# Three input loads instead of four, and pair 0 stored in two equal halves

**Trace summary.** One profiled execution on the slowest core, in us unless ns is written; L12 is line 12 of the kernel. 1 busy time (PEld: TensorE's weight loads), 2 busy tenths in 40 slices (PEclk: granted clock), 3 DMA queues, 4 the chain that ended last, 5 costly groups with the idle time before them and its releaser, 6 DMA issues.

```text
span 57.2 us, 228 instructions; the slowest of 8 cores (56.5 to 57.2 us)
## 1 busy us (share of the span) xinstructions
PE 6.8 (12%) x80; PEld 6.2 (11%) x80; DVE 35.4 (62%) x17; POOL 1.7 (3%) x5
## 2 busy tenths in 40 slices
PE   0030410099960000000000000000000000000000
PEld 0020400099950000000000000000000000000000
DVE  0009679999999999999999999999300000000000
POOL 1000001800000000000000000000000000000000
DMA  0696799999999999999999999999999999999940
GB/s 0 164 291 113 235 312 428 448 402 384 367 355 344 355 367 349 349 355 361 355 332 361 361 361 349 355 338 349 349 344 361 344 361 361 338 344 361 361 155 11
DMA packets 3024, 18.35 MB, mean 321 GB/s; under 512 B 336, under 2 KB 592, under 8 KB 1104
## 3 DMA queue, kind: packets, MB, share of 16 engines
q10 hardware_dynamic: 2448, 16.78, 82.5%
q1 hardware_dynamic: 576, 1.57, 10.5%
HBM read 1.57 MB, written 16.78 MB: 321 GB/s over the span
## 4 chain that ended last, share of the span: by engine, by line
DVE 54%; DMA 8%; DVEq 4%; PE 2%; SPq 1%; issue 0%
DVE products_sb L129 54%; DMA aw_sb<-aw_near 8%; DVEq L43 4%; PE ps_proj L116 2%; SPq L74 1%; SPq L73 1%
## 5 line engine op out<-in xcount | busy, mean ns | idle before, releaser
L129 DVE TENSOR_TENSOR products_sb<-ps_proj,head_sb 128x2048 f32<-128x2048 f32 (+2 forms) x17 | 35.4, 2155 | 5.1 <-PE ps_proj L116 5.1
L112 PE MATMUL ps_proj<-aw_sb,a_twice 64*128 64x64 f32 x48 | 5.4, 420 | 3.9 <-POOL a_twice L90 3.9
L112 PEld LDWEIGHTS ps_proj<-aw_sb,a_twice 64*128 64x128 f32 x48 | 5.2, 328 | 4.1 <-POOL a_twice L90 4.1
L90 POOL COPY a_twice<-aw_sb 128x1536 f32<-128x1536 f32 x1 | 1.5, 1462 | 9.4 <-DMA aw_sb<-aw_far 9.4
L116 PE MATMUL ps_proj<-aw_sb 64*64 64x64 f32 x24 | 0.9, 320 | 2.2 <-DMA aw_sb<-aw_near 2.2
L116 PEld LDWEIGHTS ps_proj<-aw_sb 64*64 64x64 f32 x24 | 0.7, 216 | 2.4 <-DMA aw_sb<-aw_near 2.4
L116 PE MATMUL ps_proj<-head_sb 64*64 64x64 f32 x8 | 0.5, 339 | 3.8 <-DMA head_sb<-head 3.8
L116 PEld LDWEIGHTS ps_proj<-head_sb 64*64 64x64 f32 x8 | 0.3, 203 | 3.8 <-DMA head_sb<-head 3.8
L157 POOL MEMSET const-float32-0.0<- 128x1 f32 x1 | 0.1, 98 | 0.2 <-issue 0.2
L157 POOL MEMSET const-bfloat16-1.0<- 128x1 bf16 x1 | 0.1, 101 | 0.0
L157 POOL MEMSET const-uint8-127<- 128x1 uint8 x1 | 0.1, 101 | 0.0
## 6 DMA issues: line engine op xcount, KB each, us to landing
products<-products_sb ACTq DMA_DIRECT2D x15, 1024.0 KB, 11.2
aw_sb<-aw_far SPq DMA_DIRECT2D x1, 768.0 KB, 7.7
products<-products_sb ACTq DMA_DIRECT2D x1, 768.0 KB, 5.9
head_sb<-b_rest SPq DMA_DIRECT2D x1, 384.0 KB, 3.7
products<-products_sb ACTq DMA_DIRECT2D x1, 256.0 KB, 5.6
head_sb<-head SPq DMA_DIRECT2D x1, 192.0 KB, 3.0
aw_sb<-aw_near SPq DMA_DIRECT2D x1, 192.0 KB, 4.8
```

The source lines that it names most:

```text
L90: nc.gpsimd.tensor_copy(a_twice[:, :, :, :], once.to_broadcast([P, PAIRS - FAR, 2, ROWS])).then_inc(a_doubled, 1)
L112: last = nc.tensor.matmul(ps_proj[:, q, h, k * E:(k + 1) * E], both, w, start=True, stop=True)
L129: nc.vector.tensor_tensor(products[:, a:z].rearrange("p (h g e) -> p h g e", h=2, e=E), proj.to_broadcast(shape), b.to_broadcast(shape), A ...
```

**Starting point.**

| | before |
|---|---|
| median of 3 runs | 59.05 us (59.01 to 59.49) |
| the profiled execution | 59.03 us; span 57.2 us on the slowest core (56.5 to 57.2) |
| TensorE, VectorE, GpSimd busy | 6.8, 35.4, 1.7 us |
| store queue (q10) | 16.78 MB, 2448 packets, 82.5% of 16 engines' span |
| load queue (q1) | 1.57 MB, 576 packets, 10.5% |
| HBM over the span | 321 GB/s |

**Task.**

```python
proj = jnp.einsum('bfe,fde->bfd', inputs_A, W)          # A: (512, 32, 64), W: (32, 64, 64)
p = proj[:, :, None, :] * inputs_B[:, None, :, :]       # B: (512, 32, 64)
return p.reshape(B_, F_ * F_, E_)                       # (512, 1024, 64), float32
```

**Change tried.**

`head` takes half of B (8 groups) instead of a quarter; a second load, `middle`, brings the other half of B and pairs 1 to 3; `far` brings pairs 4 to 15 as before. All go to one tile. Pair 0 is multiplied and stored in two pieces of 8 groups. The row of a load, per partition, is 2560, 3584 and 6144 bytes; before it was 1536, 3072, 1536 and 6144. The rows of the first two stores are 4096 bytes each; before they were 2048 and 6144. Matmuls and products are the same otherwise.

```diff
-HEAD_G = 4
+HEAD_G = 8
+AW = ROWS + E
+IN_HEAD = AW + HEAD_G * E
+NEAR_PAIRS = 3
+IN_MIDDLE = AW + G * E + NEAR_PAIRS * AW
+IN_ALL = AW + G * E + (PAIRS - 1) * AW
...
-            sp.dma_start(head_sb[:, 0:in_head], head[:, :]).then_inc(head_loaded, 16)
-            sp.dma_start(head_sb[:, in_head:], b_rest[:, :]).then_inc(b_rest_loaded, 16)
-            sp.dma_start(aw_sb[:, 0:NEAR, :], aw_near[:, :, :]).then_inc(aw_near_loaded, 16)
-            sp.dma_start(aw_sb[:, NEAR:, :], aw_far[:, :, :]).then_inc(aw_far_loaded, 16)
+            sp.dma_start(inputs_sb[:, 0:IN_HEAD], head[:, :]).then_inc(head_loaded, 16)
+            sp.dma_start(inputs_sb[:, IN_HEAD:IN_MIDDLE], middle[:, :]).then_inc(middle_loaded, 16)
+            sp.dma_start(inputs_sb[:, IN_MIDDLE:], far[:, :]).then_inc(far_loaded, 16)
...
-            n = 0
-            for q, pairs in enumerate(GROUPS):
+            dve.wait_ge(head_loaded, 16)
+            dve.wait_ge(proj_ready, 1)
+            multiply(0, 0, 0)
+            dve.wait_ge(middle_loaded, 16)
+            multiply(1, 0, 0)
+            for q in (1, 2, 3):
                 dve.wait_ge(proj_ready, q + 1)
-                for k, j in enumerate(pairs):
-                    while n < len(PIECES) and PIECES[n][0] == j:
-                        if n == 0:
-                            dve.wait_ge(head_loaded, 16)
-                        elif n == 1:
-                            dve.wait_ge(b_rest_loaded, 16)
-                        multiply(n, q, k)
-                        n += 1
+                for k, j in enumerate(GROUPS[q]):
+                    multiply(j + 1, q, k)
```

More of the change, by code:

```diff
@@ L34, in piece_spans, with projected_pairwise_products @@
     return spans
-def projected_pairwise_products(nc, head, b_rest, aw_near, aw_far, out):
+def projected_pairwise_products(nc, head, middle, far, out):
     SPANS = piece_spans()
-    NEAR = aw_near.shape[1]
-    AW = ROWS + E
-    FAR = 1 + NEAR
     with ExitStack() as ctx:
@@ L59, in projected_pairwise_products @@
         head_loaded = sem("head_loaded")
-        b_rest_loaded = sem("b_rest_loaded")
-        aw_near_loaded = sem("aw_near_loaded")
-        aw_far_loaded = sem("aw_far_loaded")
+        middle_loaded = sem("middle_loaded")
+        far_loaded = sem("far_loaded")
         a_doubled = sem("a_doubled")
@@ L71, in _ @@
         def _(sp):
-            in_head = AW + HEAD_G * E
-            sp.dma_start(head_sb[:, 0:in_head], head[:, :]).then_inc(head_loaded, 16)
-            sp.dma_start(head_sb[:, in_head:], b_rest[:, :]).then_inc(b_rest_loaded, 16)
-            sp.dma_start(aw_sb[:, 0:NEAR, :], aw_near[:, :, :]).then_inc(aw_near_loaded, 16)
-            sp.dma_start(aw_sb[:, NEAR:, :], aw_far[:, :, :]).then_inc(aw_far_loaded, 16)
+            sp.dma_start(inputs_sb[:, 0:IN_HEAD], head[:, :]).then_inc(head_loaded, 16)
+            sp.dma_start(inputs_sb[:, IN_HEAD:IN_MIDDLE], middle[:, :]).then_inc(middle_loaded, 16)
+            sp.dma_start(inputs_sb[:, IN_MIDDLE:], far[:, :]).then_inc(far_loaded, 16)
             sp.wait_ge(stored, 16 * len(PIECES))
@@ L94, in _, with quadrants @@
         @block.tensor
         def _(pe):
-            for q, pairs in enumerate(GROUPS):
[L97 to L102, removed]
-                for k, j in enumerate(pairs):
+            def quadrants(q, k, aw):
+                for h in range(2):
+                    rows = slice(h * E, (h + 1) * E)
+                    for half in range(2):
+                        last = nc.tensor.matmul(
+                            ps_proj[half * ROWS:(half + 1) * ROWS, q, h, k * E:(k + 1) * E],
+                            aw[rows, 0:ROWS], aw[rows, ROWS:AW], start=True, stop=True)
+                return last
@@ L104, in _ @@
+            pe.wait_ge(head_loaded, 16)
+            quadrants(0, 0, inputs_sb[:, 0:AW]).then_inc(proj_ready, 1)
+            pe.wait_ge(middle_loaded, 16)
+            for k, j in enumerate(GROUPS[1]):
+                last = quadrants(1, k, aw_sb[:, j - 1, :])
+            last.then_inc(proj_ready, 1)
+            pe.wait_ge(a_doubled, 1)
+            for q in (2, 3):
+                for k, j in enumerate(GROUPS[q]):
                     for h in range(2):
                         rows = slice(h * E, (h + 1) * E)
[L106 to L118, removed]
+                        last = nc.tensor.matmul(
+                            ps_proj[:, q, h, k * E:(k + 1) * E],
+                            a_twice[rows, j - DOUBLED, :, :].rearrange("p o r -> p (o r)"),
+                            aw_sb[rows, j - 1, ROWS:AW], start=True, stop=True)
@@ L132, in multiply @@
                     ALU.mult).then_inc(products_ready, 1)
-            n = 0
-            for q, pairs in enumerate(GROUPS):
-                dve.wait_ge(proj_ready, q + 1)
-                for k, j in enumerate(pairs):
-                    while n < len(PIECES) and PIECES[n][0] == j:
-                        if n == 0:
-                            dve.wait_ge(head_loaded, 16)
-                        elif n == 1:
-                            dve.wait_ge(b_rest_loaded, 16)
-                        multiply(n, q, k)
-                        n += 1
+            dve.wait_ge(head_loaded, 16)
[4 more added lines that the diff above has]
+            for q in (1, 2, 3):
+                dve.wait_ge(proj_ready, q + 1)
+                for k, j in enumerate(GROUPS[q]):
+                    multiply(j + 1, q, k)
 def kernel(r_inputs_A, r_inputs_B, L0_rec_W):
@@ L153 @@
     batch, F, _ = A.shape
-    near = len(GROUPS[1])
     spans = piece_spans()
     nc = bacc.Bacc("TRN2", target_bir_lowering=False, num_devices=CORES)
-    head = nc.dram_tensor("head", (P, ROWS + E + HEAD_G * E), F32, kind="ExternalInput").ap()
-    b_rest = nc.dram_tensor("b_rest", (P, (G - HEAD_G) * E), F32, kind="ExternalInput").ap()
-    aw_near = nc.dram_tensor("aw_near", (P, near, ROWS + E), F32, kind="ExternalInput").ap()
-    aw_far = nc.dram_tensor("aw_far", (P, PAIRS - 1 - near, ROWS + E), F32, kind="ExternalInput").ap()
+    head = nc.dram_tensor("head", (P, IN_HEAD), F32, kind="ExternalInput").ap()
+    middle = nc.dram_tensor("middle", (P, IN_MIDDLE - IN_HEAD), F32, kind="ExternalInput").ap()
+    far = nc.dram_tensor("far", (P, IN_ALL - IN_MIDDLE), F32, kind="ExternalInput").ap()
     out = nc.dram_tensor("products", (P * spans[-1][1],), F32, kind="ExternalOutput").ap()
-    projected_pairwise_products(nc, head, b_rest, aw_near, aw_far, out)
+    projected_pairwise_products(nc, head, middle, far, out)
     W_cols = W.reshape(PAIRS, 2, E, E).transpose(1, 3, 0, 2).reshape(P, PAIRS, E)
@@ L169 @@
         A_cols = A_core.reshape(ROWS, PAIRS, 2, E).transpose(2, 3, 1, 0).reshape(P, PAIRS, ROWS)
-        AW = np.concatenate([A_cols, W_cols], axis=2)
+        aw = np.concatenate([A_cols, W_cols], axis=2)
         B_rows = B_core.reshape(ROWS, 2, G * E).transpose(1, 0, 2).reshape(P, G * E)
-        arrays.append({
-            "head": np.ascontiguousarray(np.concatenate([AW[:, 0], B_rows[:, :HEAD_G * E]], axis=1)),
-            "b_rest": np.ascontiguousarray(B_rows[:, HEAD_G * E:]),
-            "aw_near": np.ascontiguousarray(AW[:, 1:1 + near]),
-            "aw_far": np.ascontiguousarray(AW[:, 1 + near:])})
+        rows = np.concatenate([aw[:, 0], B_rows, aw[:, 1:].reshape(P, -1)], axis=1)
+        arrays.append({"head": np.ascontiguousarray(rows[:, :IN_HEAD]),
+                       "middle": np.ascontiguousarray(rows[:, IN_HEAD:IN_MIDDLE]),
+                       "far": np.ascontiguousarray(rows[:, IN_MIDDLE:])})
     results = run_bass_kernel_spmd(nc, arrays, core_ids=list(range(CORES))).results
```

16 lines of the change are left out of this document (9 added, 7 removed).

**Predicted.** The prediction took the DMA engines to bound the kernel, with only the beginning able to change the end. Pair 1 starting 0.3 us sooner, about two thirds (0.2 us) counted at the end, gave 58.85 us, range 58.2 to 59.5.

**After the run.** The edit saved 0.58% of the run time.

| | before | after |
|---|---|---|
| median | 59.08 us (58.87 to 59.49, 19 runs) | 58.72 us (58.31 to 60.04, 19 runs) |
| ratio | | 0.9942, 95% interval 0.9921 to 0.9964 |
| the profiled execution | 59.03 us, span 57.2 us | 58.75 us, span 57.0 us (56.4 to 57.0) |
| store queue, share of 16 engines | 82.5% | 82.3% |
| load queue, packets and share | 576, 10.5% | 432, 10.3% |

Ratios are to runs of the kernel before taken beside each kernel (medians 59.13 us beside the first four experiments, 59.04 beside the last two). They leave out runs in a slower state that some executions show (60.04 and 59.34 us here); the profiled executions without the wait for the middle load and with three quarters of B were such ones, so only their early stretches are read.

A forecast was written before the change was run, and what follows sets the result against it.

The forecast's parts named there:

- the DMA engines bound the kernel and only its beginning could change: Whole kernel: engines busy nine tenths or more from about 7 us at about 350 GB/s; only the beginning can change the end.
- one load fewer and no short rows bring the middle load: Loading: larger head lands at about 4.1 us, middle at 5.4 to 6; about 1.0 us had been lost before.
- 350 KB per us: Loading: pace read from 192 KB in at 3.76 us and 576 KB at 4.86 us, applied to the new loads.
- pair 1 start at 7.1 to 7.2 us: VectorE's chain: pair 0 done at 7.1 us, so pair 1 starts at 7.1 to 7.2 instead of 7.48, 0.3 us gained.
- The 0.2 us that the forecast took off: End of kernel: about two thirds of the 0.3 us gained at pair 1's start, counted as 0.2 us.
- the start of pair 1 is what counts: After pair 0: what counts is when pair 1, the first full piece, is made; 0.3 us sooner there.
- might stand idle for part of the time gained: After the loads: with loads done sooner, engines may stand idle for part of the second they gained.
- a first store 0.9 us later: Pair 0's first store: head 4.1, matmuls and hand-over 0.57, half a pair about 1.2 give 5.9 us, before about 5.0.
- The strongest way that the forecast named to a slower kernel: Middle load as late as 6.9 us: pair 0's second half ends at 8.1, everything behind moves 0.6 us, to 59.65 us.

The follow-up runs named there:

- the first four experiments: Against the changed kernel: quarter of B in first load, 1.0081; middle load cut in two, 0.9958; pair 0 in old pieces, 0.9986; no middle-load wait up to pair 1, 0.9956.
- the last two: Against the changed kernel: middle load cut in two with pair 0 in old pieces, 0.9978; three quarters of B in the first load, 0.9971.

**Why the number was right and most of the way to it was not.**

The main cause: most of the 0.58% comes from how pair 0 is supplied, that is, half of B in the first load and two equal halves to store, and not from there being fewer loads with longer rows. With four loads again, and the larger first load and the halves kept, the kernel took 0.9958 of the time before (0.9933 to 0.9984). With three loads and the old quarter of B in the first it took 1.0081 (1.0053 to 1.0108). With three loads each of the two parts shows by itself: half of B instead of a quarter in the first load, with the old pieces, took the ratio from 1.0081 to 0.9986, and the equal halves took it on to 0.9942. All kernels, with the megabytes moved from 2 to 10 us (5 us and 3 us times the mean GB/s of eight cores in those stretches):

| B in the first load | loads | stores of pair 0, KB | ratio | MB, 2 to 10 us |
|---|---|---|---|---|
| a quarter (before) | 4 | 256, 768 | 1 | 2.18 |
| a quarter | 3 | 256, 768 | 1.0081 | 1.96 |
| half | 3 | 256, 768 | 0.9986 | 2.09 |
| half | 4 | 256, 768 | 0.9978 | 2.31 |
| three quarters | 3 | 768, 256 | 0.9971 | 2.29 |
| half | 4 | 512, 512 | 0.9958 | 2.33 |
| half; pair 0's second half and pair 1 made without a wait for the middle load | 3 | 512, 512 | 0.9956 | 2.36 |
| half (the change) | 3 | 512, 512 | 0.9942 | 2.31 |

In the large the ratio follows the megabytes: the two kernels with three loads and a late second store are the lowest, and one of them is the slowest by far. In the small it does not: 2.29 to 2.36 go with 0.9942 to 0.9978, and 2.09 was no slower than the 2.18 of before.

Point by point:

- That the DMA engines bound the kernel and only its beginning could change was right. From 20 to 54 us the rate is 352 GB/s before and 354 after on the cores shown. The Trainium skill (DMA: Bandwidth & Descriptors, Specifications) puts the memory's share of one core at about 358 GB/s; the trace agrees with its 352 and 354.
- The forecast had one load fewer and no short rows bring the middle load (the other half of B and pairs 1 to 3) at 5.4 to 6 us. That step failed: it landed at 6.8 us on average, 7.3 on the slowest core. The error was to carry on at 350 KB per us, read from the landings of the first two loads on one core of the kernel before. Over its eight cores they landed at 3.69 and 5.31 us, 237 KB per us, and the next 192 KB took until 6.87. Those 192 KB (pairs 1 to 3) landed at 6.6 with four loads and half of B first, and merged at 6.8: neither rows nor number of loads moved it much. The merge even delays the rest of B, from some 5.0 us as a load of its own to 6.8. Merging the 384 and the 192 KB, with the quarter kept, cost 0.8%: on the core read, a product waited 3.00 us for the whole of it. The Trainium skill (DMA: Bandwidth & Descriptors, Bandwidth) advises batching into transfers of at least 1 MiB. The merged load, 576 KB, is a step that way, and the stretch from 2 to 7 us did move more (231 against 214 GB/s), but the kernel got slower, and the measurement decides.
- The forecast therefore had pair 1 start at 7.1 to 7.2 us, 0.3 us sooner. That failed too: it started at 7.93 on average, before at 7.90; the 7.48 of the forecast was one core's. The 0.2 us that the forecast took off for it had no such source, so that its 58.85 us stands near the 58.72 is luck.
- The claim that the start of pair 1 is what counts fell too: in the kernel that makes pair 0's second half and pair 1 without waiting for the middle load, pair 1's store was issued 0.9 us earlier than in the changed kernel, and the ratio was 0.9956 (0.9930 to 0.9982), no better than 0.9942.
- That the engines, with denser loads, might stand idle for part of the time gained came out: the share from 10 to 12 us fell from 0.94 to 0.81. But the reason that the forecast gave, a first store 0.9 us later, did not hold. It was issued at 5.8 us on average instead of 5.0, yet its first packet went out at 7.4 us; before, at 8.0. In every kernel here it started between 7.4 and 8.0 us, whether issued at 5.0 or at 6.9. So the larger first piece, issued by 6.9 us, started no later than the 8.0 us of the quarter in the kernel before.
- The strongest way that the forecast named to a slower kernel, 59.65 us, was a middle load at 6.9 us. It came at 6.8, and the time was 58.72. Slower by that much was only the kernel with three loads and a quarter of B in the first (59.64 us), where the second store is issued at 9.1 us and the engines' share from 7 to 10 us falls to 0.71.

What supplies the gain, as far as the traces bear it: the loading stretch moves 231 to 246 GB/s in all six kernels tried against 214 before, and the equal halves keep it. With three loads the old pieces let the engines fall to a share of 0.78 from 7 to 10 us, the halves hold 0.93; 0.9986 against 0.9942 is the price. With four loads neither cut runs dry there (0.98 with the old pieces, 0.97 with the halves), and the cut is worth 0.0020, within the intervals.

Left open: why the loading stretch of the kernel before is the slowest, for which there is one profiled execution; and whether merging adds anything to the halves (0.9942 against 0.9958). All kernels tried also hold the inputs in one tile where the kernel before has two; the old loads and pieces in one tile were not run, so what that does is not shown. That a stretch lost early is in part made good by a higher rate afterwards fits the traces: by 12 us the kernel with three loads and a quarter of B had moved 2.68 MB per core, the one with three loads, half of B and the old pieces 2.85, the changed one 3.02 and the one with four loads and the halves 3.10, and from 14 to 20 us they moved 379, 370, 363 and 360 GB/s. The kernel before, with 2.99 MB and then 358 GB/s, does not fit into this row, and the cause was not tried.

**What to carry to other kernels.**

Before counting a delayed store as a loss, look in the trace when its first packet moves: a store that is issued later need not start later, as those issued at 5.0 to 6.9 us here, which all started between 7.4 and 8.0. When merging loads, ask which consumer now waits for the end of the merged one, and give the load before it enough to keep the store queue filled until then. In a kernel bound by its transfers, compare the bytes moved by a given time, on all cores, rather than the start of one instruction, and look at more than one time: the lead of 0.13 MB at 10 us was 0.03 at 12 and 0.13 again at 54.

**What the runs showed of the hardware.**

- The first store's packets came late while loads were under way: 3.0 us from issue to first packet in the kernel before (5.0 to 8.0 us), 1.6 after, but 0.8 to 0.9 us for stores issued when the loads were nearly done (the second store at 9.09 us with a quarter of B and three loads: 9.91; the first at 6.87 with three quarters: 7.8). Nine tenths of the load packets were through by 7.4 to 7.8 us in every kernel. These are means over eight cores of the trace's packet times. The Trainium skill (DMA: Bandwidth & Descriptors, Queues, rings and completion order) has each engine take turns between the queues that it has work for; by that, as an estimate from the 0.8 to 0.9 us, the store of the kernel before would have begun at about 5.9 us. The trace shows 8.0, and that decides; what held it was not tried.
- A rate above the steady one is possible for a while: 439 GB/s from 10 to 12 us on a core of the kernel before, against 352 from 20 to 54 us. Over its eight cores it was 389 GB/s in that stretch on average, and 352 later.
- The row length of a store mattered little: a packet of 2048 bytes took 84 ns, of 4096 159 ns, of 6144 236 ns in the first 12 us, so pair 0's 1 MB took 2.56 us of the 16 engines before and 2.55 after.
